# Additions, expert weights and row sums moved inside a fused attention and expert-mix layer

## The chip, the cores and the metric

The kernel runs as one program on all 8 cores of a Trainium2 chip. Each of the 4 sequences is shared by two cores. An even core has role "a": the first 1152 tokens, 9 chunks of 128. An odd core has role "b": it first rebuilds the recurrent state of those 1152 tokens in a cheap form, and then computes the remaining 896 tokens, 7 chunks. No core waits for another. The time of a run is the device time of the slowest core, in microseconds (us), and lower is better. Only the even cores can be the slowest here, so the text speaks of role "a", whose tiles end in `_a`.

## The reference

The hidden states are 4 x 2048 tokens x 2048 features, in float32. The layer computes, per sequence:

```
q, k, v, s = x@Wq, x@Wk, x@Wv, clip(x@Ws)      # 16 heads: 64, 64, 128, 64 wide
o  = gated slot attention of (q, k, v, s)      # two scans over time, a softmax between them
o  = o * rsqrt(mean(o^2) + eps) * weight * g * sigmoid(g)        # g = x@Wg
x  = layernorm(x + o@Wo)
a  = softmax(relu(x@W1 + b1) @ W2 + b2)        # weights of 8 experts, per token
vx = V_k x  (64 numbers for each expert k);  out = sum_k a_k * U_k vx_k
y  = layernorm(x + out)
```

## The kernel before, in words

There is no scheduler. A small class collects five lists of instructions, one for each engine (`P.streams`), in the order in which the Python code calls the helpers `mm` (TensorE), `v_tt`, `v_ts`, `v_stt` (VectorE), `s_act`, `s_copy`, `s_sum` (ScalarE), `gop` (GpSimd) and `gdma`, `ydma` (transfers issued on the GpSimd and the SyncE queue). Every engine runs its list strictly in order, and a wait in front of an instruction holds up everything behind it on that engine. Since the helpers hold the instruction, nearly all rows of the profile carry the line of a helper: L246 is every matmul, L266 every two-operand VectorE operation, L290 and L296 are ScalarE operations. L1160 is the VectorE operation that adds an expert product to a row, and L1208 the last normalization. Going by the names of the tiles says more.

TensorE accumulates a product in a PSUM bank of 128 x 512 numbers. `unit` (L330) is such a product: 16 matmuls into one bank. The names of the banks are P0 and P1 (in the rows `p`), NP and OB (`no`), AW[0] and AW[1] (`aw`), ST (`st`) and TB (`tb`). `next_bank` gives the banks of a list in turn, by the counter `rot`. `set_free` notes which instruction has read a bank last, and the next product that goes into this bank waits for it. So an eviction that is late on VectorE stops TensorE one or two products later.

The stages, in order:

1. s products for the slots, with the exponential.
2. The attention loop (L902 to L986), 36 iterations `j` (4 groups of heads x 9 chunks), and two more (`j = NIT, NIT + 1`) that drain a pipeline of four steps: scores, softmax (`sm_den`, `sm_max`, `sm_exp`, `sm_end`), weights, output (`dve_ot`). The projections q, k, v, g of later iterations stand between them (`run`), and in the last group products of the output projection Wo: `wo_unit(c, n)` multiplies chunk c with the quarter n of Wo, and its `post` adds the bank to the row `x1[c]` (the "x1 addition"). Three of these stand in iterations 33 to 35, four in the two drain iterations, and two directly behind the loop (L990), each with the banks of the list it is given.
3. The remaining Wo products, with the statistics of the first layernorm, and its transposed output `x2fm` ("x2" below).
4. W1, relu, W2 (`h_unit`, `al_unit`): the expert weights. First for 6 chunks, then for the last 3.
5. V (`vx_unit`): four products of 128 x 384 for the last three chunks, copied from PSUM into `vx` by ScalarE. Then `alpha_mul`: a matmul with 16 rows spreads the expert weights `aT` over the partitions, and VectorE multiplies `vx[j]` with it.
6. U (`u_pair`): per chunk two pairs of banks. VectorE adds each to `x1[c]` and sums the row (`u_part`), ScalarE sums the squares. `ln2` computes mean and scale from the sums with some 128 x 1 operations, and `norm` scales the row, in two parts, each sent out by SyncE. For the last chunk the second pair is split in two parts of 512 columns, and its norm is split between VectorE and GpSimd.

Of the kernel before, what the change touches and what calls it, by code (L numbers as in the profile page):

```python
# [8 lines left out]
F32 = mybir.dt.float32  # L9
# [6 lines left out]
D = 2048  # L16
# [8 lines left out]
KC = D // 128  # L25
# [114 lines left out]
def emit(nc, sh, role):  # L140
# [46 lines left out]
    def small(name, cols, dt):  # L187
        o = off[0]
        off[0] += (cols * mybir.dt.size(dt) + 31) // 32 * 32
        return tile(name, cols, dt, o)  # L190
# [32 lines left out]
    scrb = tile("scrb", D, BF16, off[0])  # L223
    vx = [small(f"vx{i}", TM, BF16) for i in range(4)]
    off[0] = max(off[0], toff + D * 2)
    hT = [small(f"hT{i}", 512, BF16) for i in range(3)]
    ut = small("ut", 4 * D, BF16)
    al_f = small("al_f", 8 * GC, F32)
# [36 lines left out]
    def v_tt(out, a, b, op, waits=()):  # L265
        return vop(lambda v: v.tensor_tensor(out, a, b, op), waits)  # L266
# [4 lines left out]
    def v_ts1(out, a, s1, op0, waits=()):  # L271
        return vop(lambda v: v.tensor_scalar(out, a, s1, None, op0), waits)
# [530 lines left out]
    def dve_ot(it):  # L803
        for h in range(4):
            t = v_stt(ot.ap(h * 128, 128), OB[:, h * 128:(h + 1) * 128], rs4.ap(h, 1),
                      ng[it % 2].ap(h * 128, 128), ALU.mult, ALU.mult,
                      [rs_tok[it], g_tok[it], oT_mm.get(it - 1)] if h == 0 else [])
        set_free(OB, t)
        gate_done[it] = t
# [10 lines left out]
    def wo_unit(c, n, banks, mid=None):  # L820
        bank = next_bank(banks)
        m = unit(bank[:, :], bank, lambda k: ofm.ap(k * TM + c * 128, 128), lambda k: wo[n].ap(k * 512, 512),
                 KC, [of_tok[g * NM + c] for g in range(NG)], wo_tok[n], mid)

        def post():
            xs = x1[c].ap(n * 512, 512)
            a = v_tt(xs, bank[:, :], xs, ALU.add, [m, x1_tok[c]])
            set_free(bank, a)
            wo_done[(c, n)] = (m, a)
        return m, post  # L830
# [71 lines left out]
    for j in range(NIT + 2):  # L902
        g, c = divmod(j, NM)
        f1, f2, f3 = [], [], []
        if j + 1 < NIT:
            f1.append(("v", j + 1))
        if j < NIT:
            f2 += extra.get(j, [])
            if not f2 and g == NG - 1 and c >= 3 and len(wo_list) > 2 * NM - early:
                f2.append(("o",))  # L910
            if 0 < j < NIT - 1:
                f3.append(("g", j - 1))
            elif j == NIT - 1:
                f1.append(("g", j - 1))
                f3.append(("g", j))
        else:
            f1.append(("o",))
            f2.append(("o",))
        if j == (NG - 1) * NM:
            x1_load(0, [np_mm[j - 1]])  # L920


        wi = j - 2 if 0 <= j - 2 < NIT else None
        ai = j if j < NIT else None
        toks = []
        if ai is not None:
            toks.append(pe_scores(ai))
        if wi is not None:
            toks.append(pe_weights(wi))
        if ai is not None:  # L930
            pk = pe_prep(ai)
            act_ke(ai, pk)
        if toks:
            dve_masks(wi, ai, toks)
        if j == NIT:
            dve_ot(j - 3)
        for post in pend_g:
            post()
        pend_g = []
        if 0 <= j - 3 < NIT and j != NIT:  # L940
            dve_ot(j - 3)
        posts = [run(f) for f in f1]


        b_np = pe_num_den(j) if j < NIT else None
        b_o = pe_outputs(wi) if wi is not None else None
        b_st = None
        if j < NIT and c + 1 < NM:
            b_st = state_update(j)
        elif j < NIT and g + 1 < NG and NPF:  # L950
            b_st = prefix_state(g + 1)
        b_ct = pe_ct(j - 1) if 0 <= j - 1 < NIT else None
        b_ot = pe_ot(j - 3) if 0 <= j - 3 < NIT else None

        for post in posts:
            post()
        if b_np:
            r2 = sm_den(j, b_np)
        if b_st:
            st_s1[j + 1] = state_out_v(j + 1, c + 1 == NM, b_st)  # L960
        if b_np:
            o3 = sm_max(j, b_np, r2)
        if b_ct:
            act_ct(j - 1, b_ot or b_ct)
        if b_ot:
            act_of(j - 3, b_ot)
        if b_np:
            ex = sm_exp(o3)
        if b_o:
            q = act_sq(wi, b_o)  # L970
        if j < NIT and c == NM - 1:
            kq_free[g % 2] = [np_mm[j]]
        ahead = [f for f in f2[:1] if f[0] in "kq"]
        for f in ahead:
            run(f)()
        if b_np:
            sm_end(j, ex)
        if b_o:
            dve_ms(wi, q)
        if b_st:  # L980
            state_out_s(j + 1, b_st, st_s1[j + 1])
        if b_o:
            act_rs(wi)
        for f in f2[len(ahead):]:
            run(f)()
        pend_g = [run(f) for f in f3]  # L986

    last = NIT - 1
    dve_ot(last)
    for _ in range(2):  # L990
        cc, n = wo_list.pop(0)
        wo_unit(cc, n, gen[:3])[1]()
    b_ot = pe_ot(last)
    act_of(last, b_ot)

# [67 lines left out]
    def chunks_of(tiles):  # L1063
        return range(tiles[0][0] // 128, (tiles[-1][0] + tiles[-1][1]) // 128)
# [59 lines left out]

    vx_tok, ae_tok = {}, {}

    def vx_unit(t, j, banks):
        t0, w = t
        bank = next_bank(banks)
        m = unit(bank[:, 0:w], bank, lambda k: v2.ap(k * KR + j * 128, 128), lambda k: x2fm.ap(k * TM + t0, w),  # L1130
                 KC, [x2_tok[cc] for cc in chunks_of([t])], t_v2)
        ev = s_copy(vx[j].ap(t0, w), bank[:, 0:w], [m, ot_end, *xb_mm])
        set_free(bank, ev)
        vx_tok[(t0, j)] = ev
        return m
# [36 lines left out]
    def u_pair(c, h2, npair, split=False):  # L1172

        two, parts = pairs[turn[0] % npair]
        turn[0] += 1
        ms = [u_bank(c, 2 * h2 + i, bank) for i, bank in enumerate(parts)]
        if split:
            for i, bank in enumerate(parts):
                u_part(c, 1 + i, 1024 + 512 * i, 512, bank[:, :], [ms[i]])
        else:  # L1180
            t = u_part(c, h2, h2 * 1024, 1024, two[:, 0:1024], [ms[1]])
            for bank in parts:
                set_free(bank, t)

    def ln2(c, split):

        b = c % 3
        m, u, q = mv[c], us[b], uq[b]
        (a0, q0), (a1, q1) = sums[(c, 0)], sums[(c, 1)]
        e0 = v_ts1(q.ap(4, 1), q.ap(0, 1), eps_ap, ALU.add, [q0])  # L1190
        s0, last_ = u.ap(0, 1), 1
        if split:
            a0 = v_tt(u.ap(4, 1), u.ap(0, 1), u.ap(1, 1), ALU.add, [a0, a1])
            e0 = v_tt(q.ap(4, 1), q.ap(4, 1), q.ap(1, 1), ALU.add, [e0, q1])
            s0, last_ = u.ap(4, 1), 2
            a1, q1 = sums[(c, 2)]
        mu = v_ts(u.ap(5, 1), s0, u.ap(last_, 1), 1.0 / D, ALU.add, ALU.mult, [a0, a1])
        d = v_ts1(u.ap(6, 1), u.ap(5, 1), nb1.ap(c, 1), ALU.add, [mu])
        nv = v_stt(q.ap(5, 1), u.ap(6, 1), u.ap(6, 1), q.ap(4, 1), ALU.mult, ALU.subtract, [d, e0])
        l = s_act(m.ap(2, 1), q.ap(5, 1), AF.Ln, bias=q.ap(last_, 1), scale=-1.0, waits=[nv, q1])  # L1200
        r = s_act(m.ap(3, 1), m.ap(2, 1), AF.Exp, scale=-0.5, waits=[l])

        nb = v_stt(u.ap(7, 1), u.ap(5, 1), -1.0, m.ap(3, 1), ALU.mult, ALU.mult, [r])

        def norm(eng, lo, n, sem):
            xs = x1[c].ap(lo, n)
            o = (vop if eng == "v" else gop)(
                lambda e: e.tensor_scalar(xs, xs, m.ap(3, 1), u.ap(7, 1), ALU.mult, ALU.add), [nb, r])  # L1208
            ydma(yout[c * 128:c * 128 + 128, lo:lo + n], xs, sem, [o])
            return o  # L1210

        if split:
            norm("v", 0, 1216, "OD0")
            norm("g", 1216, 832, "OD1")
        else:
            norm("g", 0, 1024, "OD0")
            s_used[b] = [norm("g", 1024, 1024, "OD1"), l]
# [38 lines left out]
    for i, et in enumerate(order):  # L1256
# [7 lines left out]
                alpha_mul(first_g, *muls.pop(0), at1, [NP, OB, *AW])  # L1264
        elif todo and n_u - len(todo) <= (i - 2) * n_u // 17:
            u_step(2)
    for j in range(4):
        vx_unit(t, j, pb2)
        if j == 0:
            al_unit(False, True)  # L1270
            at2 = alpha(second_g)
        if todo and j < 3:
            u_step(2)
        if j == 2:
            at2 = alpha_T(second_g, at2)
    while todo:
        u_step(2)
    for j in range(4):
        alpha_mul(second_g, t, j, at2, pb2)
    cs = chunks_of(second_g)  # L1280
    todo += [("u", c, h2) for c in cs for h2 in range(2)]
    while todo:
# [168 lines left out]
```

How the kernel before makes its waits and increments, by code:

```python
    def wait(self, eng, toks):  # L47
        for tok in toks:
            if tok is None:
                continue
            sem, n = tok
            if n <= 0 or self.seen[eng].get(sem, 0) >= n:
                continue
            self.seen[eng][sem] = n
            h = self.h[sem]
            self.streams[eng].append(lambda e, h=h, n=n: e.wait_ge(h, n))
# [4 lines left out]
    def inc(self, eng, sem, fn, dn=1):  # L61
        self.n[sem] += dn
        h = self.h[sem]
        self.streams[eng].append(lambda e, fn=fn, h=h, dn=dn: fn(e).then_inc(h, dn))
        return (sem, self.n[sem])
```

## Time and profile before

| | us |
|---|---|
| median of three runs | 891.55 (891.05 to 891.7) |
| the profiled execution | 890.84 |
| its span (slowest core, core 4) | 889.3 |
| spans of the even cores | 887.1, 889.0, 889.3, 887.9 |
| spans of the odd cores | 856.7, 856.3, 859.7, 857.6 |
| busy of core 4: TensorE / VectorE / ScalarE / GpSimd | 845.4 / 364.0 / 343.2 / 150.8 |

The busy time is that of core 4. TensorE is busy for 95% of the span, so what matters is where it is not, and what lies behind its last matmul. The profile's 40 slices show TensorE at 3 tenths in the first slice (22 us) and at 2 tenths in the last one. All rows below are of core 4.

### The profile page before, as it was taken

The page shows a single profiled execution, that of the slowest core. Times are in us where ns is not written, and L with a number is a line of the kernel's source. Part 1 is how long each engine was busy: PE and PEld are TensorE (multiplying, and loading weights), DVE is VectorE, ACT ScalarE, POOL GpSimd, SP SyncE. Part 2 cuts the span into 40 slices and gives each one's busy share as a digit, 9 for nine tenths or more (in the row PEclk, how much of TensorE's full clock was granted, in tenths as well). Part 3 has the DMA queues.
Part 4 walks back from the last instruction along what each step waited for, and adds up shares of the span by engine and source line. Part 5 has one row for each costly group of instructions (what it writes and reads, how often), then busy time and mean ns, then how long its engine had stood idle before and what let it go on. Part 6 is the DMA issues. An engine that isn't in the chain of part 4 may idle for free.

```text
span 889.3 us, 15119 instructions; the slowest of 8 cores (856.3 to 889.3 us)
## 1 busy us (share of the span) xinstructions
PE 845.4 (95%) x5521; PEld 455.7 (51%) x5585; DVE 364.0 (41%) x862; ACT 343.2 (39%) x746; POOL 150.8 (17%) x196
## 2 busy tenths in 40 slices
PE   3899999999999999999999999999999999999992
PEld 1344555555555555555555554444445666655540
DVE  1121244554555545454555554455553000023344
ACT  0111246555656456555655555101122222223333
POOL 6000012211222112112121222002112000001113
PEclk9899999999999999999999999999999999999997
DMA  8999902240422314221540226937703910005224
GB/s 136 161 171 169 162 1 48 49 83 14 96 48 48 65 32 95 49 48 28 116 95 1 84 56 172 268 87 136 149 1 77 181 29 1 1 14 129 95 95 193
DMA packets 13617, 77.46 MB, mean 87 GB/s; under 512 B 1632, under 2 KB 1632, under 8 KB 6624
## 3 DMA queue, kind: packets, MB, share of 16 engines
q0 software_dynamic: 9504, 57.51, 36.3%
q1 hardware_dynamic: 4032, 18.90, 5.5%
q8 instruction: 47, 0.77, 0.4%
q14 instruction: 34, 0.28, 0.1%
HBM read 124.47 MB, written 9.44 MB: 151 GB/s over the span
## 4 chain that ended last, share of the span: by engine, by line
PE 93%; DMA 2%; issue 2%; DVE 1%; ACT 1%; POOL 1%; POOLq 0%; DVEq 0%; ACTq 0%
PE p L246 64%; PE no L246 19%; PE tb L246 4%; PE aw L246 4%; DMA ws_a<-wsp 2%; PE st L246 1%; ACT sqd_a L293 0%; POOL xfm_a L300 0%; DVE x_a L266 0%; ACT mv_a L290 0%; POOL x_a L1208 0%; POOL ws_a L300 0%; POOLq L1348 0%; DVE x_a L1160 0%; DVE vx_a L266 0%
## 5 line engine op out<-in xcount | busy, mean ns | idle before, releaser
L246 PE MATMUL p<-s_a,xfm_a 128*128 128x512 bf16 x1117 | 253.0, 379 | 1.8
L246 PEld LDWEIGHTS p<-s_a,xfm_a 128*128 128x128 bf16 x1152 | 111.2, 98 | 123.9
L550 POOL TENSOR_TENSOR ng_a<-ng_a,gt_a 128x512 f32<-128x512 f32 x36 | 45.8, 1271 | 300.4 <-ACT gt_a L290 241.2
L246 PE MATMUL p<-x2fm_a,s_a 128*128 128x384 bf16 x512 | 87.5, 326 | 0.0
L266 DVE TENSOR_TENSOR awm_a<-aw,cbs 128x1024 bf16<-128x1024 f32 (+1 forms) x38 | 44.4, 1168 | 99.7 <-PE aw L246 99.7
L246 PE MATMUL p<-s_a,ofm_a 128*128 128x512 bf16 x341 | 78.2, 379 | 3.3 <-DVE x_a L266 2.8
L246 PE MATMUL p<-xfm_a,wq_a 128*128 128x384 bf16 x384 | 66.2, 326 | 0.0
L246 PEld LDWEIGHTS p<-x2fm_a,s_a 128*128 128x128 bf16 x512 | 48.4, 97 | 32.1 <-issue 0.6
L246 PE MATMUL p<-xfm_a,wk_a 128*128 128x384 bf16 x384 | 64.4, 326 | 0.0
L246 PEld LDWEIGHTS p<-s_a,ofm_a 128*128 128x128 bf16 x352 | 33.7, 98 | 40.7 <-issue 2.9
L246 PE MATMUL no<-s_a,ofm_a 128*128 128x512 bf16 x219 | 50.7, 379 | 0.3
L246 PEld LDWEIGHTS p<-xfm_a,wk_a 128*128 128x128 bf16 x384 | 37.1, 98 | 23.4
L290 ACT ACTIVATE gt_a<-gt_a 128x512 f32<-128x512 f32 x72 | 45.4, 630 | 6.9 <-ACT gt_a L290 0.4
L246 PEld LDWEIGHTS p<-xfm_a,wq_a 128*128 128x128 bf16 x384 | 36.7, 98 | 22.1
L296 ACT COPY ke_a<-tb 128x512 bf16<-128x512 bf16 x36 | 21.1, 585 | 69.6 <-PE tb L246 69.5
L246 PE MATMUL p<-ws_a,xfm_a 128*128 128x512 bf16 x109 | 29.0, 416 | 17.7 <-DMA ws_a<-wsp 17.6
L246 PE MATMUL no<-x2fm_a,s_a 128*128 128x384 bf16 x256 | 43.6, 326 | 0.0
L580 POOL TENSOR_SCALAR dg_a<-cbs,psf_a 128x128 bf16<-128x128 bf16 x64 | 37.8, 601 | 26.2 <-DVE s1bd_a L278 26.1
L275 DVE SCALAR_TENSOR_TENSOR ot_a<-no,rs_a,ng_a 128x128 bf16<-128x128 f32 x144 | 40.2, 343 | 0.0
L290 ACT ACTIVATE gt_a<-ng_a 128x512 f32<-128x512 f32 x36 | 22.7, 630 | 40.6 <-DVE ng_a L269 39.0
L290 ACT ACTIVATE hT_a<-p,cfs 128x384 bf16<-128x384 f32 x32 | 18.5, 578 | 47.5 <-PE st L246 42.4
L293 ACT ACTIVATE sqd_a<-x_a,nbs_a 128x1024 bf16<-128x1024 f32 (+1 forms) x19 | 21.0, 1104 | 40.2 <-DVE x_a L1160 20.4
(150 smaller groups left out, 1094.4 us busy)
## 6 DMA issues: line engine op xcount, KB each, us to landing
s_a<-w1p POOLq DMA_DIRECT2D x10, 1024.0 KB, 14.2
x_a<-x_main SPq DMA_DIRECT2D x9, 1024.0 KB, 12.2
s_a<-wvp POOLq DMA_DIRECT2D x8, 1024.0 KB, 17.1
s_a<-wgp POOLq DMA_DIRECT2D x8, 1024.0 KB, 11.9
s_a<-wop POOLq DMA_DIRECT2D x8, 1024.0 KB, 13.1
y<-x_a SPq DMA_DIRECT2D x16, 512.0 KB, 2.7
xfm_a<-xt_main POOLq DMA_DIRECT2D x12, 384.0 KB, 25.7
ws_a<-wsp POOLq DMA_DIRECT2D x8, 512.0 KB, 30.1
```

Of the source, the lines that this page charges most:

```text
L246: return t.matmul(out, lhsT, rhs, start=start, stop=stop, is_transpose=tp, skip_group_check=skip)
L266: return vop(lambda v: v.tensor_tensor(out, a, b, op), waits)
L275: return vop(lambda v: v.scalar_tensor_tensor(out, a, s, b, op0, op1), waits)
L290: return sop(lambda s: s.activation(out, a, func, bias=bias, scale=scale), waits)
L293: return sop(lambda s: s.activation(out, a, func, bias=bias, scale=scale, accum_out=acc), waits)
L296: return sop(lambda s: s.copy(out, a), waits)
L550: g_tok[it] = gop(lambda e: e.tensor_tensor(b, b, gt.ap(0, 512), ALU.mult), [sg, n])
L580: d = gop(lambda e, p=p: e.tensor_scalar(dg[b].ap(p * 128, 128), ident, pf[p], None, ALU.mult), [tp, t_cb, np_mm.get(it - 2)])
```

## The change

There are three parts, all in the code that both roles share.

A. In iteration `NIT - 1` the x1 addition of the Wo product is put ahead of `sm_end` and `dve_ms` on VectorE; the two products behind the loop use all four banks, beginning at NP.

B. The four `alpha_mul` matmuls move into the middle of the last V product (behind its eighth matmul of 16). Three of them go to NP, OB and AW[0] and are multiplied into `vx[0]` to `vx[2]` as before. That for `vx[3]` goes to AW[1], is copied by ScalarE into a new float32 tile `asp`, and the last V product is no longer copied by ScalarE: VectorE multiplies its bank with `asp` straight into `vx[3]`.

C. For the last chunk, two 128 x 1 operations of `ln2` (one sum, one addition of eps) are put on VectorE between the two 512-column parts, and a third one is put later. The last norm is 1280 columns on VectorE and 768 on ScalarE, in place of 1216 and 832 on VectorE and GpSimd.

```
-        ahead = [f for f in f2[:1] if f[0] in "kq"]
+        ahead = [f for f in f2[:1] if f[0] in "kq" or j == NIT - 1]
 ...
     dve_ot(last)
+    rot[0] = 1
     for _ in range(2):
         cc, n = wo_list.pop(0)
-        wo_unit(cc, n, gen[:3])[1]()
+        wo_unit(cc, n, gen)[1]()
...
+    def vx_unit(t, j, banks, mid=None, spread=None):
...
+        if spread is not None:
+            e = v_tt(vx[j].ap(t0, w), bank[:, 0:w], asp.ap(0, w), ALU.mult, [m, spread[0], ot_end, *xb_mm])
+            set_free(bank, e)
+            for cc in chunks_of([t]):
+                ae_tok[(cc, j)] = e
+            return m
...
         if split:
-            for i, bank in enumerate(parts):
-                u_part(c, 1 + i, 1024 + 512 * i, 512, bank[:, :], [ms[i]])
+            u_part(c, 1, 1024, 512, parts[0][:, :], [ms[0]])
+            ln2_early(c)
+            u_part(c, 2, 1536, 512, parts[1][:, :], [ms[1]])
...
+    def ln2_early(c):
+        u, q = us[c % 3], uq[c % 3]
+        e0 = v_ts1(q.ap(4, 1), q.ap(0, 1), eps_ap, ALU.add, [sums[(c, 0)][1]])
+        s0 = v_tt(u.ap(4, 1), u.ap(0, 1), u.ap(1, 1), ALU.add, [sums[(c, 0)][0], sums[(c, 1)][0]])
+        early[c] = (s0, e0)
...
         if split:
-            norm("v", 0, 1216, "OD0")
-            norm("g", 1216, 832, "OD1")
+            norm("v", 0, 1280, "OD0")
+            norm("s", 1280, 768, "OD1")
...
-    for j in range(4):
-        alpha_mul(second_g, t, j, at2, pb2)
+    def mid(k):
+        if k == 8:
+            t0, w = t
+            m = mm(AW[1][:, 0:w], cbs.ap(256 + 3 * 128, 128, 0, 16), aT.ap(0, w, 0, 16), True, True,
+                   [at2, t_cb] + fr(AW[1]), inc=True)
+            spread[0] = s_copy(asp.ap(0, w), AW[1][:, 0:w], [m])
+            set_free(AW[1], spread[0])
+            rot[0] = 2
+            for j in range(3):
+                alpha_mul(second_g, t, j, at2, [NP, OB, AW[0]])
+            rot[0] = last_bank
+    last_bank = rot[0] + 1
+    vx_unit(t, 3, pb2, mid, spread)
```

A new line near the start shifts the line numbers of the changed kernel: L246 becomes L247, L266 becomes L267, and so on.

VectorE at the end of iteration `NIT - 1`, before (`okb`, `sm`, `rr`, `cbf` are the softmax, `ms` the mean of squares, `x_a<-p` the x1 addition, `awm` the masks of the next iteration):

```order
L266 TENSOR_TENSOR okb_a<-okb_a,mx_a 128x256
L281 TENSOR_REDUCE sm_a<-okb_a 128x4
L284 RECIPROCAL sm_a<-sm_a 128x4
L266 TENSOR_TENSOR rr_a<-okb_a,rr_a 128x256
L266 TENSOR_TENSOR cbf_a<-rr_a,sm_a 128x256
L281 TENSOR_REDUCE ms_a<-sq_a 128x4
L266 TENSOR_TENSOR x_a<-p,x_a 128x512
L266 TENSOR_TENSOR awm_a<-aw,cbs 128x2x256
```

and the same place in the changed kernel:

```order
L267 TENSOR_TENSOR okb_a<-okb_a,mx_a 128x256
L267 TENSOR_TENSOR x_a<-p,x_a 128x512
L282 TENSOR_REDUCE sm_a<-okb_a 128x4
L285 RECIPROCAL sm_a<-sm_a 128x4
L267 TENSOR_TENSOR rr_a<-okb_a,rr_a 128x256
L267 TENSOR_TENSOR cbf_a<-rr_a,sm_a 128x256
L282 TENSOR_REDUCE ms_a<-sq_a 128x4
L267 TENSOR_TENSOR awm_a<-aw,cbs 128x2x256
```

The addition has moved ahead of five operations. On TensorE nothing moves at this place.

TensorE around the last V product, before (`v_a,x2fm_a` is V, `aT_a` the expert weights, `ut_a,vx_a` is U):

```order
L246 MATMUL p<-x2fm_a,v_a 128x384 x16
L246 MATMUL tb<-cbs,al_hl_a 16x128 x3
L246 MATMUL p<-x2fm_a,v_a 128x384 x16
L246 MATMUL p<-aT_a,cbs 128x384 x4
L246 MATMUL no<-ut_a,vx_a 128x512 x8
```

and now:

```order
L247 MATMUL p<-x2fm_a,v_a 128x384 x16
L247 MATMUL tb<-cbs,al_hl_a 16x128 x3
L247 MATMUL p<-x2fm_a,v_a 128x384 x8
L247 MATMUL aw<-aT_a,cbs 128x384
L247 MATMUL no<-aT_a,cbs 128x384 x2
L247 MATMUL aw<-aT_a,cbs 128x384
L247 MATMUL p<-x2fm_a,v_a 128x384 x8
L247 MATMUL no<-ut_a,vx_a 128x512 x8
```

The four spreading matmuls stand inside the V product, in four different banks, and U follows directly on V.

VectorE in the last chunk, before:

```order
L1160 SCALAR_TENSOR_TENSOR x_a,us_a<-x_a,rst_a,p 128x512 x2
L272 TENSOR_SCALAR uq_a<-uq_a,cfs 128x1
L266 TENSOR_TENSOR us_a<-us_a 128x1
L266 TENSOR_TENSOR uq_a<-uq_a 128x1
L269 TENSOR_SCALAR us_a<-us_a 128x1
L272 TENSOR_SCALAR us_a<-us_a,nb_a 128x1
L275 SCALAR_TENSOR_TENSOR uq_a<-us_a,uq_a 128x1
```

and now:

```order
L1168 SCALAR_TENSOR_TENSOR x_a,us_a<-x_a,rst_a,p 128x512
L273 TENSOR_SCALAR uq_a<-uq_a,cfs 128x1
L267 TENSOR_TENSOR us_a<-us_a 128x1
L1168 SCALAR_TENSOR_TENSOR x_a,us_a<-x_a,rst_a,p 128x512
L270 TENSOR_SCALAR us_a<-us_a 128x1
L273 TENSOR_SCALAR us_a<-us_a,nb_a 128x1
L267 TENSOR_TENSOR uq_a<-uq_a 128x1
L276 SCALAR_TENSOR_TENSOR uq_a<-us_a,uq_a 128x1
```

Two small operations have moved between the two 512-column parts, and the addition of `uq` has moved behind two operations on `us`.

## Rows read from the trace of the kernel before

**Rows 1.** Spans and mean granted clock of cores, the slowest core:

```profile
core 4: 889.3 us, clock 0.989
```

**Rows 2.** Waits of TensorE: engine, line, waited for, us in total, times, longest:

```profile
PE p L246 <- DVE x_a L266: 2.8, 2, 1.8
```

**Rows 3.** Timeline, end of iteration NIT - 1: start, duration, engine, line, operation, [idle before]:

```profile
542.63 3.62 PE L246 MATMUL p<-s_a,xfm_a 128*128 128x512 bf16 x16
...
544.14 0.43 DVE L266 TENSOR_TENSOR okb_a<-okb_a,mx_a 128x256 f32<-128x256 f32 x1
...
547.30 0.68 DVE L266 TENSOR_TENSOR x_a<-p,x_a 128x512 f32<-128x512 f32 x1
...
548.24 3.61 PE L246 MATMUL p<-s_a,ofm_a 128*128 128x512 bf16 x15 [1.77 <-DVE x_a L266]
```

**Rows 4.** Timeline, the Wo products behind the loop:

```profile
564.76 1.12 DVE L275 SCALAR_TENSOR_TENSOR ot_a<-no,rs_a,ng_a 128x128 bf16<-128x128 f32 x4
...
571.06 0.69 DVE L266 TENSOR_TENSOR x_a<-p,x_a 128x512 f32<-128x512 f32 x1 [2.83 <-PE p L246]
...
572.11 6.85 PE L246 MATMUL p<-s_a,ofm_a 128*128 128x512 bf16 x31 [1.01 <-DVE x_a L266]
```

**Rows 5.** Loads of the rows x1[3] to x1[8], issued from 546.3 us:

```profile
DMA to landing us min/median/max: 4.8/22.6/38.1
```

**Rows 6.** Timeline, the last V product, the expert weights and the first U bank:

```profile
855.79 2.77 PE L246 MATMUL p<-x2fm_a,v_a 128*128 128x384 bf16 x16
856.06 0.46 ACT L296 COPY aT_a<-tb 16x384 bf16<-16x384 bf16 x1
...
858.50 0.33 PE L246 MATMUL p<-aT_a,cbs 16*128 16x384 bf16 x1
...
860.95 1.96 PE L246 MATMUL no<-ut_a,vx_a 128*128 128x512 bf16 x7 [0.16 <-DVE vx_a L266]
860.97 0.56 DVE L266 TENSOR_TENSOR vx_a<-vx_a,p 128x384 bf16<-128x384 bf16 x1 [0.18 <-PE p L246]
```

**Rows 7.** Granted clock (PEclk) and TensorE's busy time in a stretch:

```profile
860.00:865.00 5.00, 4.24 (x19) 1.00 0.00 0
```

**Rows 8.** Timeline, the last chunk:

```profile
869.68 1.89 PE L246 MATMUL p<-ut_a,vx_a 128*128 128x512 bf16 x8
...
876.22 2.37 POOL L1208 TENSOR_SCALAR x_a<-x_a,mv_a,us_a 128x1024 f32<-128x1024 f32 x2 [2.34 <-DVE us_a L275]
...
876.96 0.74 DVE L1160 SCALAR_TENSOR_TENSOR x_a<-x_a,rst_a,p 128x512 f32<-128x512 f32 x1
...
877.75 0.84 DVE L266 TENSOR_TENSOR us_a<-us_a 128x1 f32<-128x1 f32 x1
...
878.04 0.72 ACT L293 ACTIVATE sqd_a<-x_a,nbs_a 128x512 bf16<-128x512 f32 x1
...
879.71 0.29 ACT L290 ACTIVATE mv_a<-uq_a 128x1 f32<-128x1 f32 x1 [0.85 <-DVE uq_a L275]
...
880.68 0.91 DVE L1208 TENSOR_SCALAR x_a<-x_a,mv_a,us_a 128x1216 f32<-128x1216 f32 x1
880.80 1.69 POOL L1208 TENSOR_SCALAR x_a<-x_a,mv_a,us_a 128x832 f32<-128x832 f32 x1 [2.21 <-DVE us_a L275]
```

**Rows 9.** Groups by shape, busy us, mean ns: a 128 x 1 addition; ScalarE over 1024 columns:

```profile
L266 DVE TENSOR_TENSOR uq_a<-uq_a 128x1 f32<-128x1 f32 x1 | 0.1, 146 | 0.0
...
L293 ACT ACTIVATE sqd_a<-x_a,nbs_a 128x1024 bf16<-128x1024 f32 x17 | 19.5, 1148 | 38.7 <-DVE uq_a L272 19.5 <-DVE x_a L1160 19.0
```

**Rows 10.** Timeline in the attention loop, GpSimd and VectorE side by side:

```profile
417.11 1.19 POOL L580 TENSOR_SCALAR dg_a<-cbs,psf_a 128x128 bf16<-128x128 bf16 x2
417.20 0.57 DVE L266 TENSOR_TENSOR okb_a<-okb_a,mx_a 128x256 f32<-128x256 f32 x1
```

**Rows 11.** Stretches at the end: the busy time of the engines, PEclk, DMA share, GB/s:

```profile
883.00:884.00 1.00, 0.00 (x0) 0.00 (x0) 0.00 (x0) 0.00 (x0) 0.00 (x0) 0.50 0.99 394
...
885.00:886.00 1.00, 0.00 (x0) 0.00 (x0) 0.00 (x0) 0.00 (x0) 0.00 (x0) 0.50 0.20 66
```

More of the change, by code:

```diff
@@ L225, in emit @@
     off[0] = max(off[0], toff + D * 2)
+    asp = tile("asp", 384, F32, off[0])
     hT = [small(f"hT{i}", 512, BF16) for i in range(3)]
@@ L1125, in emit @@
     vx_tok, ae_tok = {}, {}
-    def vx_unit(t, j, banks):
+    def vx_unit(t, j, banks, mid=None, spread=None):
         t0, w = t
@@ L1130, in vx_unit @@
         m = unit(bank[:, 0:w], bank, lambda k: v2.ap(k * KR + j * 128, 128), lambda k: x2fm.ap(k * TM + t0, w),
-                 KC, [x2_tok[cc] for cc in chunks_of([t])], t_v2)
+                 KC, [x2_tok[cc] for cc in chunks_of([t])], t_v2, mid)
+        if spread is not None:
[4 more added lines that the diff above has]
+            return m
         ev = s_copy(vx[j].ap(t0, w), bank[:, 0:w], [m, ot_end, *xb_mm])
@@ L1183, in u_pair @@
                 set_free(bank, t)
+    early = {}
+    def ln2_early(c):
[3 more added lines that the diff above has]
+        early[c] = (s0, e0)
     def ln2(c, split):
@@ L1188, in ln2 @@
         m, u, q = mv[c], us[b], uq[b]
-        (a0, q0), (a1, q1) = sums[(c, 0)], sums[(c, 1)]
-        e0 = v_ts1(q.ap(4, 1), q.ap(0, 1), eps_ap, ALU.add, [q0])
-        s0, last_ = u.ap(0, 1), 1
+        last_ = 2 if split else 1
+        a1, q1 = sums[(c, last_)]
         if split:
[L1193 to L1197, printed above, removed]
+            a0, e0 = early[c]
+        else:
+            a0, q0 = sums[(c, 0)]
+            e0 = v_ts1(q.ap(4, 1), q.ap(0, 1), eps_ap, ALU.add, [q0])
+        mu = v_ts(u.ap(5, 1), u.ap(4 if split else 0, 1), u.ap(last_, 1), 1.0 / D, ALU.add, ALU.mult, [a0, a1])
         d = v_ts1(u.ap(6, 1), u.ap(5, 1), nb1.ap(c, 1), ALU.add, [mu])
+        if split:
+            e0 = v_tt(q.ap(4, 1), q.ap(4, 1), q.ap(1, 1), ALU.add, [e0, sums[(c, 1)][1]])
         nv = v_stt(q.ap(5, 1), u.ap(6, 1), u.ap(6, 1), q.ap(4, 1), ALU.mult, ALU.subtract, [d, e0])
@@ L1206, in norm @@
             xs = x1[c].ap(lo, n)
-            o = (vop if eng == "v" else gop)(
-                lambda e: e.tensor_scalar(xs, xs, m.ap(3, 1), u.ap(7, 1), ALU.mult, ALU.add), [nb, r])
+            if eng == "s":
+                o = s_act(xs, xs, AF.Identity, bias=u.ap(7, 1), scale=m.ap(3, 1), waits=[nb])
+            else:
+                o = (vop if eng == "v" else gop)(
+                    lambda e: e.tensor_scalar(xs, xs, m.ap(3, 1), u.ap(7, 1), ALU.mult, ALU.add), [nb, r])
             ydma(yout[c * 128:c * 128 + 128, lo:lo + n], xs, sem, [o])
@@ L1271, in emit @@
             at2 = alpha(second_g)
-        if todo and j < 3:
+        if todo:
             u_step(2)
         if j == 2:
+            while todo:
+                u_step(2)
             at2 = alpha_T(second_g, at2)
-    while todo:
-        u_step(2)
-    for j in range(4):
-        alpha_mul(second_g, t, j, at2, pb2)
+    spread = [None]
+    def mid(k):
[6 more added lines that the diff above has]
+            rot[0] = 2
+            for j in range(3):
+                alpha_mul(second_g, t, j, at2, [NP, OB, AW[0]])
+            rot[0] = last_bank
+    last_bank = rot[0] + 1
+    vx_unit(t, 3, pb2, mid, spread)
     cs = chunks_of(second_g)
```

## The prediction

> **What bounds the kernel now.** I read the spans first, since only the slowest core counts: core 4, 889.3 us [rows 1]. The odd cores end some 30 us earlier, so what the change does to role b cannot show. The table of busy time then says that TensorE works for 95% of the span. An engine that is this full makes the search short: time can only be gained where TensorE idles, where it does less work, or behind its last matmul. So the second view is TensorE's waits. Apart from the first loads they are few, and the two that part A is near are one entry: 2.8 us in two waits for an x1 addition [rows 2]. The timeline gives their places [rows 3, 4]. The third view is the timeline of the last V product [rows 6], and the fourth that of the last chunk, where TensorE has been idle since 869.68 + 1.89 = 871.6 us and the chain runs over VectorE, ScalarE, GpSimd and the output transfer [rows 8, 11].
>
> **Part A, first wait.** In iteration NIT - 1 TensorE runs the Wo product, then the last g product (542.63 to 546.25), four short matmuls, and at 548.24 - 1.77 = 546.47 wants the bank of that Wo product. Its addition ran at 547.30 to 547.98, behind the softmax's end and the mean of squares, and TensorE started at 548.24, 0.26 us after it [rows 3]. The product had been ready since before the g product began, at 542.63. Moved ahead of `sm_end` it starts when the operation in front of it ends, at 544.57 [rows 3], and ends at 545.25, so that the bank is free at 545.51. TensorE wants it at 546.47: the wait goes, 1.77 us. Behind the addition wait five softmax operations. The first of them waited 0.6 us for ScalarE's exponential before, so the addition's 0.68 fills this gap: the softmax is late by 0.1 us, and nobody on TensorE asks for it before the next drain iteration. What is late next? The masks and `dve_ot` of iteration NIT: they are no longer behind the addition, so they move forward by some 0.5 us, while TensorE moves forward by 1.77. `dve_ot` then ends near 549.1, and TensorE's output matmuls come at 549.9, so the cover shrinks to about 0.6 us (an estimate from the same timeline), but holds.
>
> **Part A, second wait.** Behind the loop the second product used the P bank that the next one needed again: its addition ran at 571.06 to 571.75, and TensorE waited 1.01 us for it [rows 4]. With four banks in turn the two products use NP and OB, and the next one P0, whose last addition is a product or more back. That wait goes. OB is read by the last `dve_ot`, which ends at 565.88 [rows 4]; the product in OB would start at 567.26 on the old clock and both move forward together, a cover of 1.4 us. Sum of A: 2.8 us. Bounds: 2.3, if a wait of 0.5 us for masks or banks comes in at the drained iterations, and 2.8, since there is no more idle time to take.
>
> What A brings must survive 300 us of work. Between 572 and 855 us TensorE waits for no load, and the loads that this stretch starts are released by TensorE's own products, so they move with it. Those that don't move are the six rows x1[3] to x1[8], landed at 38.1 us from issue at the latest, and the middle ones at 22.6 [rows 5]. With the last one issued at 548.9, that is at most 571.5 for the third and 587 for the last. The additions that want them stand behind the second and the eighth product from 572.11 on, of 3.45 us each [rows 4], less the shift: 576 and 597. The gain is kept.
>
> **Part B.** The last V product ran at 855.79 to 858.56, and behind it the four spreading matmuls (the first at 858.50) waited for the two P banks, that is for ScalarE's copy and for VectorE, so that the first U bank started at 860.95 and stopped again at its fourth matmul until `vx[3]` was multiplied, at 860.97 + 0.56 = 861.53 [rows 6]. Now: the weights `aT` are in SBUF at 856.52 [rows 6], and half of the V product is done at 855.79 + 8 x 0.17 = 857.2, the 0.17 being 2.77 over 16. So the spreading matmuls don't wait; being as wide as a V matmul, they cost 4 x 0.17 = 0.7 us, and the V product ends at 859.2. VectorE has then multiplied `vx[0]` to `vx[2]` (3 x 0.56, from 857.6), starts on `vx[3]` at 859.3 and ends at 859.9. ScalarE's copy into `asp` (0.46 as that of `aT`) lies beside the second half of the V product. TensorE begins U at 859.2 and is released for its fourth matmul at 859.9 instead of 861.53: 1.6 us. Bounds: a multiplication from PSUM with a float32 operand has no row of its own; the copied form takes 0.56 [rows 6], the float32 addition of 256 columns 0.43 [rows 3] and that of 512 columns 0.69 [rows 4], so 0.5 to 0.7. The four matmuls cost between 0.65 and 4 x 0.33 = 1.3, the 0.33 being what the first of them shows alone [rows 6]. That makes 0.9 to 1.7, and I take 1.6, since matmuls of this width follow each other at 0.17 in the V product. Everything behind, U and the rounds of VectorE and ScalarE, hangs on this start and moves with it.
>
> **Part C.** In the last chunk the old order was: two parts (the second 876.96 to 877.70), then the small operations. One of them, an addition of 128 x 1, took 0.84 us from 877.75, where its like takes 0.15 [rows 8, 9]. It ended at 878.59, when GpSimd's two norm instructions of the chunk before ended, which had run since 876.22. So such an addition waits while GpSimd reads SBUF. Now it stands between the two parts, at about 877.1, inside the first of the two GpSimd instructions, and holds the second part up. How long? [Rows 10] show an addition that started 0.09 us after the first of two GpSimd instructions in a row: it took 0.57 in place of 0.43 and was over before the pair was. It came in between them. Here the first instruction ends at 876.22 + 2.37 / 2 = 877.41, so I let the addition end at 877.41 and the second part run until 878.1, 0.4 us late. ScalarE's squares then end at 878.9 (before 878.76). The mean and its difference follow at 878.25 and 878.57, the moved addition costs 0.15, and the variance is ready at 879.1: the logarithm starts at 879.26 instead of 879.71 [rows 8], a gain of 0.45 us. The steps of 0.3 between dependent small operations are those of the same timeline.
>
> The Trainium skill (page "SBUF — State Buffer", section "SBUF: two separate sides") says that GpSimd and a VectorE operation with two SBUF inputs share a port pair that is "an exclusive lock": whoever starts first holds it "for the whole instruction", and the other blocks fully. The stall of 0.84 us agrees with it; the page doesn't say who comes next when GpSimd has a second instruction waiting, and that is the rival below.
>
> The norm: VectorE 0.91 x 1280 / 1216 = 0.96. GpSimd took 1.69 beside it, ScalarE needs for 768 columns the middle of 0.72 and 1.15 [rows 8, 9], 0.94. So ScalarE ends with VectorE, where GpSimd ended 0.9 us after it. That gain is mostly hidden: 1.05 MB goes out either way, at 394 GB/s with a DMA share of 0.99, which is 2.7 us, and is through soon after 885, so it began near 882.4 [rows 11]. The first transfer starts the stream, and it starts after VectorE's part: 0.4 us earlier, and the second follows without a gap. C brings 0.4. Bounds: -0.4 and 0.9.
>
> **Sum.** 2.8 + 1.6 + 0.4 = 4.8 us. The profiled execution took 890.84, 1.5 more than its span, and becomes 886.0; it was 0.7 below the median of the three runs. On the median: 891.55 - 4.8 = 886.7.
>
> **The rivals.**
>
> *GpSimd keeps the port for both instructions.* The addition then ends at 878.59, the second part at 879.3, ScalarE's squares at 880.1, the logarithm starts at 880.2, 0.5 us later than before. C costs about 0.4 instead of bringing 0.4: 887.5. For it: the addition at 877.75 gives no sign of a chance before 878.59. Against: [rows 10]. By the rule of the page named above alone it would be open. Chance 0.2.
>
> *Part B gains little.* The spreading matmuls inside the V product cost 0.33 each and the float32 multiplication 0.7; or VectorE is late with `vx[0]`. B is 0.8, the time 887.5. Chance 0.13. With both rivals 888.3.
>
> *A is given back.* A bank or mask in the two drain iterations comes 1.8 us late and takes the place of the wait: 888.5 to 889.5. Against it stands the cover of 0.6 and more. Chance 0.07.
>
> *Slower: the clock.* If the 16-row matmuls and the stop in U let TensorE's granted clock fall to its lower level (1.2 of 2.4 GHz) for the last U products, each us of TensorE's work costs another. TensorE leads VectorE by 5.4 us at the end (871.6 against 876.96, the last part [rows 8]), and 4.8 are gained, so it is slower by 1.8 us from 12 us of work on; the V and U products of the last stage are about 25 us of work, which would give 891.55 + 25 - 5.4 - 4.8 = 906. Against it: the same matmuls with longer gaps between them leave the clock at 1.00 [rows 7], and the 0.50 of the last stretches stands where TensorE has long ended [rows 11]. Chance 0.02.
>
> The forecast itself has 0.58.
>
> **How the numbers follow.** Two measurements of this kernel tell about 0.2%, 1.8 us, from no change. The forecast, the first and the second rival are all beyond it: 0.91. The third is partly inside, and so is an error in all three terms at once: with it 0.07 for the same, and 0.02 for slower. The range reaches from 885.6, where C brings 0.9 and the runs lie 0.5 lower than the three shown, to 888.4, where the first two rivals hold together.
>
> **What would show it.** A: no wait of TensorE for `x_a` in the list of waits, and TensorE's products behind 572 us earlier by 2.8. B: the first U bank starts 1.7 us earlier relative to the last V product, with a pause of less than a us at its fourth matmul, and no ScalarE copy of the last V product. C: the 128 x 1 addition between the parts takes 0.3 us or, if the rival holds, over 1; the logarithm comes 0.45 us earlier relative to the first part; the output stream is full from its first byte to its last. A total gain under 3 us or over 6 makes the prediction wrong, as does a new wait of TensorE above 0.5 us in either place.

## The result and the profile after

| | before | changed |
|---|---|---|
| median | 891.55 us (five runs) | 884.03 us (six runs) |
| ratio | | 0.9919 (0.9909 to 0.9929) |
| profiled execution, its span | 890.84, 889.3 | 884.17, 882.6 |
| spans of the even cores | 887.1 to 889.3 | 880.7 to 882.6 |

A sixth run of the kernel before took 1039.26 us, in a slower state in which some cores show a lower granted clock; such runs are left out here and in all comparisons below.

The change brings 7.2 us by the ratio (6.3 to 8.1), 7.5 by the medians. 4.8 were forecast, and the time lies below the stated range. The slowest core of the changed kernel's profile is core 2, while the rows ahead were of core 4. The cores start their work apart by a us or two, with the first loads, so what is compared below is always the distance between two events of one core.

TensorE's waits (engine, line, waited for, us in total, times, longest) in the changed kernel:

```profile
PE p L247 <- DMA ws_a<-wsp: 17.5, 3, 12.4
PE no L247 <- DMA ws_a<-wsp: 0.4, 1, 0.4
PE tb L247 <- DVE bst_a L1004: 0.4, 1, 0.4
PE no L247 <- DVE vx_a L267: 0.2, 1, 0.2
```

The entry of [rows 2] is gone: TensorE no longer waits for an x1 addition. What is left are the first loads and two waits under half a us.

The timeline at the end of iteration NIT - 1, after (start, duration, engine, line, operation):

```profile
544.50 0.43 DVE L267 TENSOR_TENSOR okb_a<-okb_a,mx_a 128x256 f32<-128x256 f32 x1
544.85 0.68 DVE L267 TENSOR_TENSOR x_a<-p,x_a 128x512 f32<-128x512 f32 x1
...
546.54 0.28 PE L247 MATMUL aw<-cT_a,ke_a 64*128 64x128 bf16 x4
...
546.76 3.63 PE L247 MATMUL p<-s_a,ofm_a 128*128 128x512 bf16 x16
```

Against [rows 3]: the addition now follows the softmax's third operation, and the Wo product follows the four short matmuls with no idle time in front of it. The second place, against [rows 4]: the short matmuls of `tb` start at 569.25, and the next product at 569.48, where before it waited 1.01 us.

The last V product, after:

```profile
853.40 1.47 PE L247 MATMUL p<-x2fm_a,v_a 128*128 128x384 bf16 x8
...
854.81 0.33 PE L247 MATMUL aw<-aT_a,cbs 16*128 16x384 bf16 x1
854.98 0.48 PE L247 MATMUL no<-aT_a,cbs 16*128 16x384 bf16 x2
855.23 0.48 ACT L297 COPY asp_a<-aw 128x384 f32<-128x384 f32 x1 [1.09 <-PE aw L247]
...
855.56 1.48 PE L247 MATMUL p<-x2fm_a,v_a 128*128 128x384 bf16 x8
...
856.87 0.81 PE L247 MATMUL no<-ut_a,vx_a 128*128 128x512 bf16 x3
857.21 0.56 DVE L267 TENSOR_TENSOR vx_a<-p,asp_a 128x384 bf16<-128x384 f32 x1 [0.32 <-PE p L247]
857.91 1.24 PE L247 MATMUL no<-ut_a,vx_a 128*128 128x512 bf16 x5 [0.23 <-DVE vx_a L267]
```

The multiplication of `vx[3]` ends at 857.77, which is 4.37 us behind the start of the V product; before it was 861.53 - 855.79 = 5.74 [rows 6]. That is 1.4 us.

The last chunk, after:

```profile
872.46 2.38 POOL L1229 TENSOR_SCALAR x_a<-x_a,mv_a,us_a 128x1024 f32<-128x1024 f32 x2 [2.33 <-DVE us_a L276]
872.52 0.75 DVE L1168 SCALAR_TENSOR_TENSOR x_a<-x_a,rst_a,p 128x512 f32<-128x512 f32 x1 [0.30 <-issue]
...
873.38 0.28 DVE L267 TENSOR_TENSOR us_a<-us_a 128x1 f32<-128x1 f32 x1
873.59 0.73 DVE L1168 SCALAR_TENSOR_TENSOR x_a<-x_a,rst_a,p 128x512 f32<-128x512 f32 x1
...
875.51 0.29 ACT L291 ACTIVATE mv_a<-uq_a 128x1 f32<-128x1 f32 x1 [0.22 <-DVE uq_a L276]
...
876.47 1.03 ACT L291 ACTIVATE x_a<-x_a,us_a,mv_a 128x768 f32<-128x768 f32 x1 [0.36 <-DVE us_a L276]
876.48 0.95 DVE L1229 TENSOR_SCALAR x_a<-x_a,mv_a,us_a 128x1280 f32<-128x1280 f32 x1
```

The small addition took 0.28 us and not 0.84. It ended at 873.66, and half of GpSimd's 2.38 us, the end of the first of its two instructions, is at 873.65: it came in between the two, as the forecast had it. The second part starts 1.07 us behind the first, the logarithm 2.99 behind it (before 3.42). The two norms run side by side and end within 0.1 us of each other.

So far all is near the forecast. What is missing stands in a view that the prediction did not use, the instructions of the line at which the program's block ends. Its columns: the queue, the operation, the duration in ns (min/median/max), first and last start. Before, core 4:

```profile
L1355 POOLq DRAIN  x1: 5507/5507/5507, 883.6 to 883.6; - x1
...
L1355 SPq DRAIN  x1: 41/41/41, 886.7 to 886.7; - x1
L1355 SPq EVENT_SEMAPHORE  x1: 17/17/17, 889.2 to 889.2; - x1
```

and after, core 2:

```profile
L1391 POOLq DRAIN  x1: 5507/5507/5507, 875.2 to 875.2; - x1
...
L1391 SPq DRAIN  x1: 41/41/41, 882.4 to 882.4; - x1
L1391 SPq EVENT_SEMAPHORE  x1: 17/17/17, 882.6 to 882.6; - x1
```

A DRAIN is the instruction with which each engine closes its list, and here the program ended when all engines had done theirs. For four engines it takes 0.04 to 0.07 us. GpSimd's takes 5.5 us. Before, it began 1.1 us behind GpSimd's share of the last norm (which ended at 882.49 [rows 8]) and ended at 889.1; SyncE, which waits for the output transfers, had been ready at 886.7. So the span was ended by GpSimd, 2.4 us after SyncE had seen the last transfer. It was so on all four even cores. After, GpSimd's last work is the norm of the chunk before, its drain is over at 880.7, and the transfers, seen at 882.4, end the span, again on all four.

### The profile page after: what moved, and what is told of

Read it like the earlier page. It is cut to its first block, busy times and chain, and to the rows that moved or that the text cites. A ratio compares the mean times of both kernels' runs of the same rounds, so it can differ in the third digit from the quotient of the medians.

```text
span 882.6 us, 15183 instructions; the slowest of 8 cores (847.1 to 882.6 us)
## 1 busy us (share of the span) xinstructions
PE 848.2 (96%) x5585; PEld 455.1 (52%) x5585; DVE 363.4 (41%) x862; ACT 344.2 (39%) x747; POOL 149.4 (17%) x195
## 4 chain that ended last, share of the span: by engine, by line
PE 90%; DMA 6%; issue 1%; POOL 1%; DVE 1%; ACT 1%; POOLq 0%; DVEq 0%; ACTq 0%
PE p L247 64%; PE no L247 18%; DMA ws_a<-wsp 6%; PE tb L247 4%; PE aw L247 3%; PE st L247 1%; POOL xfm_a L301 1%; POOL ws_a L301 0%; ACT sqd_a L294 0%; DVE x_a L1168 0%; ACT mv_a L291 0%; POOLq L1384 0%; ACT x_a L291 0%; DVE bst_a L1004 0%; DVE x_a L267 0%
## 5 line engine op out<-in xcount | busy, mean ns | idle before, releaser
L247 PE MATMUL p<-s_a,xfm_a 128*128 128x512 bf16 x1152 | 260.4, 379 | 0.0
L247 PEld LDWEIGHTS p<-s_a,xfm_a 128*128 128x128 bf16 x1152 | 111.2, 98 | 123.9
L247 PE MATMUL p<-x2fm_a,s_a 128*128 128x384 bf16 x512 | 87.5, 326 | 0.0
L267 DVE TENSOR_TENSOR awm_a<-aw,cbs 128x1024 bf16<-128x1024 f32 (+1 forms) x38 | 44.4, 1168 | 99.7 <-PE aw L247 99.7
L247 PE MATMUL p<-s_a,ofm_a 128*128 128x512 bf16 x336 | 76.1, 379 | 0.0
L247 PE MATMUL p<-xfm_a,wq_a 128*128 128x384 bf16 x384 | 66.2, 326 | 0.0
L247 PEld LDWEIGHTS p<-x2fm_a,s_a 128*128 128x128 bf16 x512 | 48.4, 97 | 32.1 <-issue 0.6
L247 PE MATMUL p<-xfm_a,wk_a 128*128 128x384 bf16 x384 | 64.4, 326 | 0.0
L247 PE MATMUL no<-s_a,ofm_a 128*128 128x512 bf16 x240 | 54.4, 379 | 0.0
L247 PEld LDWEIGHTS p<-s_a,ofm_a 128*128 128x128 bf16 x336 | 32.1, 98 | 36.1
L247 PEld LDWEIGHTS p<-xfm_a,wk_a 128*128 128x128 bf16 x384 | 37.1, 98 | 23.5
L247 PEld LDWEIGHTS p<-xfm_a,wq_a 128*128 128x128 bf16 x384 | 36.7, 98 | 22.1
L247 PE MATMUL p<-ws_a,xfm_a 128*128 128x512 bf16 x112 | 29.2, 415 | 17.5 <-DMA ws_a<-wsp 17.5
L247 PE MATMUL no<-x2fm_a,s_a 128*128 128x384 bf16 x256 | 43.6, 325 | 0.0
L276 DVE SCALAR_TENSOR_TENSOR ot_a<-no,rs_a,ng_a 128x128 bf16<-128x128 f32 x144 | 40.2, 342 | 0.3 <-ACT rs_a L291 0.3
L247 PEld LDWEIGHTS no<-s_a,ofm_a 128*128 128x128 bf16 x240 | 23.1, 98 | 26.4
```

What stands on the lines that cost most here:

```text
L247: return t.matmul(out, lhsT, rhs, start=start, stop=stop, is_transpose=tp, skip_group_check=skip)
L276: return vop(lambda v: v.scalar_tensor_tensor(out, a, s, b, op0, op1), waits)
```

## The experiments

All were timed in five rounds beside the kernel before. Theory 1 is that the extra gain is this drain. Theory 2 is that one of the forecast terms was worth more.

**Part A alone.**

```
-        ahead = [f for f in f2[:1] if f[0] in "kq"]
+        ahead = [f for f in f2[:1] if f[0] in "kq" or j == NIT - 1]
 ...
     dve_ot(last)
+    rot[0] = 1
-        wo_unit(cc, n, gen[:3])[1]()
+        wo_unit(cc, n, gen)[1]()
```

> Part A alone in the kernel before. Both theories agree here: the two waits of TensorE for the x1 addition (2.8 us) go and nothing takes their place, so the time falls by 2.6 to 2.8 us. If part A had a gain that I did not see (the extra 2.8 us of the result), it would fall by 4 to 6.

Measured: ratio 0.9967 (0.9955 to 0.9979), 2.9 us (1.9 to 4.0). In its trace the two waits are gone. The term agrees with the 2.8 forecast, and a gain of 4 to 6 lies at the edge of the interval or outside.

**Part B alone** (`asp`, `vx_unit` with `mid` and `spread`, and the new end of the last stage; nothing else of the diff).

> Part B alone. By the trace of the changed kernel the first U addition starts 5.9 us after the last V product in place of 7.3: a gain of 1.4 us. If B hides the extra gain, 3 to 4 us.

Measured: ratio 0.9977 (0.9968 to 0.9986), 2.0 us (1.2 to 2.8). The trace has the waits for the x1 addition (2.6) back and those for `vx` gone. The 1.4 us of the timeline lie in the interval; 3 to 4 do not.

**The order of the last chunk alone** (`ln2_early` between the parts; the norm stays on VectorE and GpSimd).

> Only the order of the last chunk's small operations, with the last norm still 1216 columns on VectorE and 832 on GpSimd. Theory 1 (the last to end is GpSimd, which drains for 5.5 us behind its last instruction): everything up to that instruction is earlier by 0.4 to 0.6 us, so the time falls by 0.5. Theory 2 (the small operations were worth more than the 0.45 us forecast): it falls by 2 to 3 us.

Measured: ratio 0.9994 (0.9984 to 1.0003), 0.5 us (-0.3 to 1.4). That can't be told from nothing and agrees with the 0.5 expected; theory 2's 2 to 3 us are excluded. GpSimd's drain still ends last on all even cores.

**The norm alone** (`norm` also gets its branch for ScalarE, as in the diff).

```
-            norm("v", 0, 1216, "OD0")
-            norm("g", 1216, 832, "OD1")
+            norm("v", 0, 1280, "OD0")
+            norm("s", 1280, 768, "OD1")
```

> Only the last norm: 1280 columns on VectorE and 768 on ScalarE. Theory 1 (GpSimd's drain of 5.5 us ended the span in the kernel before, now it starts some 4 us earlier, and the output transfer ends the span): the time falls by 2.4 to 2.8 us, GpSimd's drain ends before the transfers do. Theory 2 (the end is the output transfer in both): at most 0.3 us.

Measured: ratio 0.9972 (0.9961 to 0.9982), 2.5 us (1.6 to 3.5). The prediction had next to nothing for this edit. The block's end in its trace:

```profile
L1358 POOLq DRAIN  x1: 5507/5507/5507, 878.4 to 878.4; - x1
...
L1358 SPq DRAIN  x1: 40/40/40, 885.9 to 885.9; - x1
```

GpSimd is done at 883.9, 2 us ahead of SyncE. The transfers themselves did not come sooner: SyncE saw the last one 10.2 to 10.6 us behind the last chunk's first part on the four even cores, where it was 10.4 before.

The four edits timed alone sum to 7.9 us, which their intervals don't tell from the 7.2 of the whole.

This still leaves a rival: that ScalarE and VectorE get through the norm faster together than VectorE and GpSimd, whose 832 columns took 1.69 us beside VectorE's [rows 8]. So the next one takes GpSimd out and puts no engine in its place.

**The norm on VectorE alone**, in the kernel before.

```
-            norm("v", 0, 1216, "OD0")
-            norm("g", 1216, 832, "OD1")
+            norm("v", 0, 1024, "OD0")
+            norm("v", 1024, 1024, "OD1")
```

> The kernel before with its last norm in two halves of 1024 columns, both on VectorE: neither ScalarE nor GpSimd takes part. Theory 1 (drain): 2.3 to 2.9 us faster than before, although fewer engines share the norm. Rival (ScalarE and VectorE working at once bring the gain): no faster than before.

Measured: ratio 0.9973 (0.9963 to 0.9983), 2.4 us (1.5 to 3.3). As much as with ScalarE's help. Its trace:

```profile
880.21 1.53 DVE L1208 TENSOR_SCALAR x_a<-x_a,mv_a,us_a 128x1024 f32<-128x1024 f32 x2
...
L1355 POOLq DRAIN  x1: 5508/5508/5508, 878.7 to 878.7; - x1
...
L1355 SPq DRAIN  x1: 41/41/41, 886.2 to 886.2; - x1
```

The rival falls.

**The changed kernel with its last norm back on VectorE and GpSimd.**

> The changed kernel with its last norm back at 1216 columns on VectorE and 832 on GpSimd. Theory 1 (drain): GpSimd ends its norm near 878.3 us on the clock of the changed kernel, drains for 5.5 us, and the span grows from 882.6 to about 885.2: 2.6 us slower than the changed kernel, about 4.8 us faster than before. Theory 2 (end is the transfer): under 1 us slower than the changed kernel.

Measured: ratio 0.9945 (0.9931 to 0.9958), 4.9 us faster than before, so 2.3 us of the changed kernel's 7.2 are given back. The changed kernel was not timed beside it; this is a difference of two ratios, uncertain by some 1.5 us. In the trace GpSimd's drain ends at 884.0, 2.4 us after SyncE was ready at 881.6.

**The drain by itself.** The changed kernel and one GpSimd instruction more, which has next to no work and waits for VectorE's last norm:

```
     while behind:
         behind.pop(0)()
+    gop(lambda e: e.memset(al_m.ap(0, 1), 0.0), [("VE", P.n["VE"])])
```

> The changed kernel plus one GpSimd instruction of next to no work (a memset of one column), that waits for VectorE's last norm. Its result is used by nobody. Theory 1: the drain starts again behind it, near 878.0 to 878.9 us, and takes 5.5 us, so the span ends at 883.6 to 884.5: 1.0 to 1.9 us slower than the changed kernel. Rival (it was GpSimd's work on the row, or its share of the port, that cost time, not the drain): no difference.

Measured: ratio 0.9954 (0.994 to 0.9968), 4.1 us faster than before: the one instruction costs 3.1 us of the 7.2, by a difference of ratios that is as uncertain as the last. Its trace, where GpSimd's drain ends 3.1 us after SyncE was ready:

```profile
875.11 0.10 POOL L1322 MEMSET al_m_a<- 128x1 f32 x1 [2.71 <-DVE x_a L1229]
...
L1392 POOLq DRAIN  x1: 5507/5507/5507, 878.1 to 878.1; - x1
...
L1392 SPq DRAIN  x1: 42/42/42, 880.5 to 880.5; - x1
```

So it is not GpSimd's work on the row, nor its meeting with VectorE, but that its list ends late. The price was above what I expected (1.0 to 1.9), because the drain began 2.9 us behind the memset and not 0.4 to 1.1, as in the traces of the changed kernel and the one before. What GpSimd does between its last instruction and its drain the profile doesn't show; on the even cores of the eleven kernels with a trace the gap was 0.3 to 2.9 us, the drain itself always 5.5. So the 3.1 us are the drain and an unexplained gap together.

**A version beyond the changed one.** In each round of the last stage VectorE stopped for ScalarE's result for 1.1 to 1.2 us (`DVE us_a L276 <- ACT mv_a`) between the two U additions of a chunk. The result is needed for the norm only. So the end of `ln2`, the operation that takes the result and the norm, becomes a function `ln2_end`, which is called behind the second addition:

```
+        if defer:
+            behind2.append(lambda: ln2_end(c, split, r, l))
+        else:
+            ln2_end(c, split, r, l)
 ...
+        if h2 == 1 and behind2:
+            behind2.pop(0)()
         if h2 == 0 and behind:
-            behind.pop(0)()
+            behind.pop(0)(npair == 3 and c < NM - 1)
 ...
```

> A version beyond the changed kernel: for the chunks of the last U stage, the small VectorE operation that needs ScalarE's result, and the norm behind it, are put behind the chunk's second U addition, so that VectorE doesn't stop for 1.15 us in each round. Expected: the last chunk's first part 2.4 us earlier than in the changed kernel, and the time 2 to 2.5 us lower, if TensorE's U products don't become the bound (they end 5 us ahead now) and GpSimd's drain still ends before the transfers. If one of these takes over, under 1 us.

Measured: ratio 0.9898 (0.9883 to 0.9913), 9.1 us faster than before. It was run once more beside the changed kernel, with a further version.

> The changed kernel once more, beside the next two on one chip. By the steps now known (2.8 for A, 1.4 for B, 0.5 for the order of C, 2.5 for GpSimd's drain) 7.2 us faster than before.

Measured: ratio 0.992 (0.9906 to 0.9933), 7.1 us, median 883.51.

> The version with the deferred operation once more: 2 us faster than the changed kernel beside it, 9.2 faster than before. If its first time was luck, 7.2.

Measured: ratio 0.9891 (0.9872 to 0.9909), 9.7 us, median 881.11 of three runs: 2.4 us under the changed kernel beside it, which is 2.6 by the ratios, with intervals that overlap a little. In the traces, the first U addition and the last chunk's first part are 13.2 us apart on all even cores of the changed kernel (859.33 and 872.52 on core 2), and with the deferral 11.2:

```profile
857.31 1.28 DVE L1168 SCALAR_TENSOR_TENSOR x_a<-x_a,rst_a,no 128x1024 f32<-128x1024 f32 x1 [1.56 <-PE no L247]
...
861.03 2.37 POOL L1239 TENSOR_SCALAR x_a<-x_a,mv_a,us_a 128x1024 f32<-128x1024 f32 x2 [9.85 <-DVE us_a L276]
...
862.77 0.64 DVE L276 SCALAR_TENSOR_TENSOR uq_a<-us_a,uq_a 128x1 f32<-128x1 f32 x1
...
866.55 0.73 DVE L276 SCALAR_TENSOR_TENSOR uq_a<-us_a,uq_a 128x1 f32<-128x1 f32 x1
...
868.54 0.75 DVE L1168 SCALAR_TENSOR_TENSOR x_a<-x_a,rst_a,p 128x512 f32<-128x512 f32 x1 [0.30 <-issue]
```

It is 2.0 and not 2.4. A small operation with two SBUF operands now meets GpSimd's norm in two rounds. In the first it takes 0.64 us in place of 0.22, ends with GpSimd's second instruction (863.41 and 863.40), and VectorE's next U addition is later by these 0.4 us. In the second it takes 0.73, but there VectorE waits for ScalarE behind it anyway, and the delay goes into that wait (0.80 in place of 1.22).

**The deferred version with VectorE's last norm in two pieces**, each sent at once.

> The deferred version with VectorE's last norm in two pieces of 640 columns, each sent at once. If the output stream of 1 MB bounds the end and starts with the first piece, SyncE sees the last transfer 0.4 us earlier after the last scale is known than in the deferred version; if the stream's end is set by the last piece's own transfer, no difference. In time 0 to 0.4 us, hardly to be told from nothing.

Measured: ratio 0.9888 (0.9873 to 0.9903), median 881.38, the same as without the split. From the VectorE operation behind the last scale to SyncE's drain it is 6.1 to 6.3 us on the four even cores (mean 6.2), and 6.1 to 6.5 (mean 6.2) in the two traces without: no 0.4 us. Here an earlier first piece did not move the end of the last.

## Why the prediction was wrong

*Part A, both waits: right.* 2.8 forecast, no wait of this kind is left, 2.9 measured alone. The covers held: none of the waits that could have taken their place appears. The first one was called 0.6 us, though the two times beside it, 549.1 and 549.9, make 0.8; it came out at 0.55 (`dve_ot` ends at 549.67, TensorE needs its bank at 550.22).

*Part B: right in its steps, a little large.* 1.6 forecast, 1.4 in the trace. The V product ended at 3.64 us from its start and not at 3.4: from the start of the last spreading matmul to the resumed product TensorE took 0.26 us and not 0.17, the spreading matmuls begin 1.41 behind its start and not 1.36, and the resumed half takes 1.48. The float32 multiplication took the 0.56 assumed.

*Part C, the small operations: right.* The addition slipped in between GpSimd's two instructions and the logarithm came 0.43 us earlier (0.45 forecast); the rival in which GpSimd keeps the port did not come.

*Part C, the norm: wrong, and this made the prediction wrong.* The failing step is the sentence that the gain of the norm "is mostly hidden: 1.05 MB goes out either way", with the bound of 0.9 for C. It takes the output transfer for what ends the span. Of the transfer itself it was right: SyncE saw its last one 0.5 us earlier (10.4 us behind the first part before, 9.9 after), which is near the 0.4 forecast, and the norm alone did not move it. But before, the span went on for 2.4 us after that, to the end of GpSimd's drain, and taking GpSimd out of the last norm removed this. With 2.3 to 2.5 us for it, the sum is 2.8 + 1.4 + 0.5 + 2.4 = 7.1, against 7.2 (6.3 to 8.1) measured. By the prediction's own sign, a total gain over 6, it was wrong.

The trace of before had the means. The last DMA stretch was through soon after 885, the span ended at 889.3, and the sum left the 4 us between without an owner: it was carried along as a constant. Some 1.5 of them lie between the end of the stream and SyncE's being ready at 886.7 (the share of the DMA engines in the stretches of 1 us is 0.20 in 885 to 886 [rows 11]), and they are there in the changed kernel too (1.3). The rest is an entry in the waits of SyncE's queue:

```profile
SPq L1355 <- PEq L1355: 2.5, 1, 2.5
```

The view names TensorE's queue as what ended the wait, but TensorE's drain had been over since 873.2. The other instructions of that line name the drain that was not.

*The chances.* 0.58 was given to a forecast whose mechanisms all came, and the time was missed nonetheless, since one more was at work; the 0.91 for faster was borne out. The range was too narrow below, since no case in it had a gain at the end of the program. Its lower end, by the terms given (C at 0.9, runs 0.5 lower), is 885.75 and not 885.6, which changes nothing.

## What to carry to other kernels

Where a change touches what runs last, follow the chain past the last transfer to the last event of the span, engine by engine, and give each us an owner. An engine that is slow to end, as GpSimd was here, should get its last work early: a small share of the last step is dear on it, even where sharing the step shortens it. When edits are small and hit different places, as here, each one can be found in the trace by the distance between two events of one core, while the absolute times move with the first loads.

## What the runs showed of the hardware

- GpSimd's drain at the end of the program took 5507 to 5517 ns on every even core of the eleven kernels, whether its last instruction was a norm of 832 columns, two norms of 1024 or a memset of one; the drains of the others took 40 to 73 ns there, once 168. Why it takes so long, and what fills the 0.3 to 2.9 us before it, is open.
- On odd cores its row is longer (8.6 us on core 1 before, 9.2 after, 7.0 with the late memset), but there it starts while GpSimd's last instruction still runs: before, at 847.8, and that norm ends at 849.58. From the end of the last instruction to the end of the drain it is 6.8 to 6.9 us on core 1 in all three. On the even cores this distance is 6.4 to 6.8 before, 5.8 to 5.9 after and 8.1 to 8.4 with the late memset. So the length of the row alone doesn't tell how late an engine ends.
- GpSimd held up a small VectorE operation with two SBUF operands: a 128 x 1 addition took 0.84 us when it met the second of GpSimd's two instructions, and 0.28 when it met the end of the first one. It could get in between the two. The other way round, GpSimd's norm of 832 columns took 1.69 us when it started 0.12 us behind VectorE's (0.91 us); by the 1.19 us of its 1024 columns it would be 0.96, an estimate.
- ScalarE's norm of 768 float32 columns took 1.03 us beside VectorE's 1280 columns in 0.95. That is what VectorE's columns make by the 0.91 for 1216 (0.96), and 0.09 more than the 0.94 that the prediction estimated for ScalarE from another operation. No run has ScalarE's norm by itself.
